# Two-bank maxima and single-bank scores in the first layer's attention

## The diff under test

One VectorE operation now reduces two heads' maxima from two adjoining banks; two such double banks serve in turn, for the turns also. The scores go to three single banks in turn, each head with its own exponential and its own semaphore count. The value products move from behind the third maximum of a step to behind its first pair. The branches for a causal layer, which the first layer does not take, are gone.

```diff
-    BANKS = 3
-    TURN = GH
+    SIDES, PAIRS = 2, 2
+    BANKS, S_BANKS = 2, 3
+    S_BATCH = PER_BATCH * GH
+    TURN = PAIRS
...
-        ps_s = psum(f"d{l}_ps_s", 4)
-        ps_m = [psum(f"d{l}_ps_m{i}") for i in range(BANKS)]
+        ps_s = [psum(f"d0_ps_s{i}") for i in range(S_BANKS)]
+        ps_m = [psum(f"d0_ps_m{i}", PAIRS) for i in range(BANKS)]
...
+        def s_item(b, offset, h):
+            nb, g, kb, _, _ = at(b, offset)
+            place = GH * (TPB * g + kb) + h
+            if place >= S_BANKS:
+                free = S_BATCH * nb + place - S_BANKS + 1
+            else:
+                free = S_BATCH * (nb - 1) + max(p for p in range(S_BATCH) if p % S_BANKS == place) + 1
+            return S_BATCH * nb + place, place % S_BANKS, free
...
-                    for pair in range(2):
+                    for h in range(GH):
...
-                            act.activation(
-                                probs[:, offset % PROBS, 2 * pair:2 * pair + 2, 0:wide],
-                                pair_scores(kb, pair),
-                                ACT.Exp, scale=L.scale).then_inc(exps, 1)
-                        if pair == 0 and kb == LAG and inside(u - 1, UNITS):
+                            act.activation(probs[:, offset % PROBS, h, :], ps_s[r][:, :], ACT.Exp, scale=L.scale
+                                           ).then_inc(exps, 1)
+                        if h == 1 and kb == LAG and inside(u - 1, UNITS):
...
-                                dve.tensor_reduce(maxima[:, h, qb:qb + 1], ps_m[r][:, :], AX.X, ALU.max
-                                                  ).then_inc(drained, 1)
+                            dve.tensor_reduce(maxima[:, SIDES * pair:SIDES * (pair + 1), qb],
+                                              ps_m[r][:, :].rearrange("p (h n) -> p h n", h=SIDES),
+                                              AX.X, ALU.max).then_inc(drained, 1)
...
-                    wait(pe, exps, exps_before(kb, n, pair))
...
+                    for side in range(SIDES):
+                        number, r, free = s_item(b, offset, SIDES * pair + side)
+                        wait(pe, exps, free)
+                        h = SIDES * pair + side
+                        pe.matmul(ps_s[r][:, :], k[g][0:M_ROW + 2, h, kb * P:(kb + 1) * P], q[g][0:M_ROW + 2, h, :],
+                                  start=True, stop=True).then_inc(s_mm, 1)
...
                     scores(b, offset, 0)
                     for_maxima(b, offset, 0)
+                    with_v(b, offset - LAG)
                     scores(b, offset, 1)
                     for_maxima(b, offset, 1)
-                    for_maxima(b, offset, 2)
-                    with_v(b, offset - LAG)
-                    for_maxima(b, offset, 3)
```

More of the change, by code:

```diff
@@ L1259, in attend @@
 def attend(nc, L, w):
-    l = L.index
     UNITS = BATCH * GROUPS
@@ L1273, in attend @@
     RUNS = [part_runs([pair[i] for pair in L.products]) for i in range(2)]
-    USED = len(L.products) * ROW
-    causal = l == 1
-    LEAD = 2 * TPB if causal else 2 * TPB - 1
-    BANKS = 3
-    TURN = GH
-    TURN_AT, LOAD_AT = (0, 0) if causal else (1, 2)
-    LAG = 2 if causal else 1
+    SIDES, PAIRS = 2, 2
+    LEAD = 2 * TPB - 1
+    BANKS, S_BANKS = 2, 3
+    S_BATCH = PER_BATCH * GH
+    TURN = PAIRS
+    TURN_AT, LOAD_AT, LAG = 1, 2, 1
     PROBS = 4
@@ L1285, in attend @@
         S = lambda name: L.semaphore(f"d_{name}")
[L1286 to L1296, removed]
-        ps_s = psum(f"d{l}_ps_s", 4)
-        ps_m = [psum(f"d{l}_ps_m{i}") for i in range(BANKS)]
-        ps_o = psum(f"d{l}_ps_o")
+        q = [sb(f"d0_q{g}", [P, GH, SEQ], F32R) for g in range(GROUPS)]
+        k = [sb(f"d0_k{g}", [P, GH, SEQ], F32R) for g in range(GROUPS)]
+        v = sb("d0_v", [P, GROUPS, TPB, GH, VC])
+        probs = sb("d0_probs", [P, PROBS, GH, SEQ])
+        maxima = sb("d0_maxima", [P, GH, TPB])
+        m_parts = sb("d0_m_parts", [P, 2, GH, TPB])
+        mT = sb("d0_mT", [2 * GH * TPB, 2, P])
+        o = sb("d0_o", [P, SEQ])
+        inv = sb("d0_inv", [P, 2, TPB, GH])
+        out = sb("d0_out", [P, TPB, P])
+        ps_s = [psum(f"d0_ps_s{i}") for i in range(S_BANKS)]
+        ps_m = [psum(f"d0_ps_m{i}", PAIRS) for i in range(BANKS)]
+        ps_o = psum("d0_ps_o")
         qk_in = [S(f"qk_in{g}") for g in range(GROUPS)]
@@ L1307, in attend @@
         s_mm, exps, pv, o_copied, o_inv = S("s_mm"), S("exps"), S("pv"), S("o_copied"), S("o_inv")
-        minus_one, o_zero, selected = S("minus_one"), S("o_zero"), S("selected")
-        tile_rows = sb(f"d{l}_rows", [P, 2, 2, ROW_W])
-        index = sb(f"d{l}_index", [P, 2, 2], I32)
+        minus_one, o_zero = S("minus_one"), S("o_zero")
+        tile_rows = sb("d0_rows", [P, 2, 2, ROW_W])
+        index = sb("d0_index", [P, 2, 2], I32)
         row_in = [S(f"row_in{i}") for i in range(2)]
@@ L1316, in attend @@
         dispatched = S("dispatched")
-        dispatch_pool, dispatch_act, dispatch_pe, dispatch_dve = dispatch(L, w, sb, ps_m[0], ps_m[1], dispatched)
+        dispatch_pool, dispatch_act, dispatch_pe, dispatch_dve = dispatch(
+            L, w, sb, ps_m[0][:, 0:SEQ], ps_m[1][:, 0:SEQ], dispatched)
         LOADS = len(RUNS[0]) + len(RUNS[1]) + 1
@@ L1342, in attend @@
         for n in range(-LEAD, STEPS + TPB):
-            for h in range(GH):
+            for pair in range(PAIRS):
                 if 0 <= n + LEAD < STEPS:
-                    items[n, h] = len(items)
+                    items[n, pair] = len(items)
             if (n % TPB == TURN_AT and 0 <= n // TPB + 1 < UNITS) or (n % TPB == LAG + 1 and 0 <= n // TPB - 1 < UNITS):
@@ L1432, in _ @@
                 for g in range(3):
-                    if USED < M_ROW:
-                        sp.wait_ge(cleared, 2 * (1, 2, GROUPS)[g])
+                    sp.wait_ge(cleared, 2 * (1, 2, GROUPS)[g])
                     load(0, g)
@@ L1442, in _ @@
                 dispatch_pool(pool)
[L1444 to L1447, removed]
+                for g in range(GROUPS):
+                    pool.memset(k[g][0:M_ROW, :, :].bitcast(F32), 0.0).then_inc(cleared, 1)
+                    pool.memset(q[g][0:M_ROW, :, :].bitcast(F32), 0.0).then_inc(cleared, 1)
                 pool.memset(tile_rows[:, :, :, :], 0.0).then_inc(rows_zero, 1)
@@ L1476, in step @@
                 def step(b, offset):
[L1477 to L1484, removed]
+                    nb, g, kb, _, u = at(b, offset)
                     if kb >= TPB - 2 and inside(u, UNITS):
@@ L1497, in step @@
                     _, _, kb, n, u = at(b, offset)
-                    for pair in range(2):
+                    for h in range(GH):
                         if inside(n, STEPS):
-                            act.wait_ge(s_mm, 2 * n + pair + 1)
+                            number, r, _ = s_item(b, offset, h)
+                            act.wait_ge(s_mm, number + 1)
                             wait(act, pv, n - PROBS + 1)
-                            wide = SEQ - first(kb)
-                            act.activation(
-                                probs[:, offset % PROBS, 2 * pair:2 * pair + 2, 0:wide],
-                                pair_scores(kb, pair),
-                                ACT.Exp, scale=L.scale).then_inc(exps, 1)
-                        if pair == 0 and kb == LAG and inside(u - 1, UNITS):
+                            act.activation(probs[:, offset % PROBS, h, :], ps_s[r][:, :], ACT.Exp, scale=L.scale
+                                           ).then_inc(exps, 1)
+                        if h == 1 and kb == LAG and inside(u - 1, UNITS):
                             act.wait_ge(pv, TPB * u)
@@ L1524, in step @@
                     mb, mg, qb, m, mu = at(b, offset + LEAD)
-                    for h in range(GH):
+                    for pair in range(PAIRS):
                         if inside(m, STEPS):
-                            number, r = item(b, offset, h)
-                            if qb == 0 and h == 0:
+                            number, r = item(b, offset, pair)
+                            if qb == 0 and pair == 0:
                                 wait(dve, m_split, mu)
[L1531 to L1538, removed]
-                                dve.tensor_reduce(maxima[:, h, qb:qb + 1], ps_m[r][:, :], AX.X, ALU.max
-                                                  ).then_inc(drained, 1)
+                            dve.wait_ge(filled, number + 1)
+                            dve.tensor_reduce(maxima[:, SIDES * pair:SIDES * (pair + 1), qb],
+                                              ps_m[r][:, :].rearrange("p (h n) -> p h n", h=SIDES),
+                                              AX.X, ALU.max).then_inc(drained, 1)
                     if qb == TPB - 1 and inside(m, STEPS):
-                        dve.wait_ge(drained, item(b, offset, GH - 1)[0] + 1)
+                        dve.wait_ge(drained, item(b, offset, PAIRS - 1)[0] + 1)
```

(17 more changed lines are left out.)

## The computation

```python
q = jnp.einsum('bnhe,ei->bnhi', q, Wp)
k = jnp.einsum('bnhe,ei->bnhi', k, Wp)
scores = jnp.einsum('bnhi,bmhi->bnhm', q, k) / math.sqrt(D)
attn = jax.nn.softmax(scores, axis=-1)
out = jnp.einsum('bnhm,bmhe->bnhe', attn, v).reshape(Bb, Nn, E)
```

## The kernel as it stood

| what | value |
|---|---|
| time, median of 3 runs | 3103.35 us (3100.64 to 3106.88) |
| profiled execution: its time, its span | 3101.58 us, 3099.7 us |
| PE busy from 300 to 500 us, and its clock | 192.47 us, 1.00 |
| DVE, ACT busy from 300 to 500 us | 172.98 us, 123.79 us |
| maxima (L1539) from 280 to 960 us | 820 (16 in a unit) |
| starts of the value products (L1628) of four steps | 700.26, 703.30, 706.92, 710.08 us |

### Its profile

One profiled execution on the slowest core, in us unless ns is written; L12 is line 12 of the kernel. 1 busy time (PEld: TensorE's weight loads), 2 busy tenths in 40 slices (PEclk: granted clock), 3 DMA queues, 4 the chain that ended last, 5 costly groups with the idle time before them and its releaser, 6 DMA issues. The chain is left out here.

```text
span 3099.7 us, 62557 instructions
## 1 busy us (share of the span) xinstructions
PE 2692.3 (87%) x15886; PEld 1845.8 (60%) x15886; DVE 1991.1 (64%) x4849; ACT 1378.8 (44%) x2189; POOL 1117.8 (36%) x1622
## 2 busy tenths in 40 slices
PE   3649999999999779999572899999999997999985
PEld 2424545545545369999561555555555555999974
DVE  2688888888888513221375778888788884333327
ACT  1316666666666512222350455545455554444431
POOL 1031111111111235540012566666666664554100
PEclk9969999999999989999755899999999999999995
DMA  6934444444444376662591777777777774777439
GB/s 221 272 79 72 71 75 70 72 67 74 71 74 71 72 254 213 212 192 71 165 297 47 166 173 168 173 171 173 171 173 167 174 173 129 228 230 225 127 94 281
DMA packets 517053, 465.58 MB, mean 150 GB/s; under 512 B 118416, under 2 KB 376304, under 8 KB 514672
## 3 DMA queue, kind: packets, MB, share of 16 engines
q1 hardware_dynamic: 471120, 396.42, 54.3%
q0 software_dynamic: 20000, 55.68, 5.0%
q10 hardware_dynamic: 25856, 12.59, 1.4%
HBM read 221.14 MB, written 115.41 MB: 109 GB/s over the span
## 5 line engine op out<-in xcount | busy, mean ns | idle before, releaser
L1539 DVE TENSOR_REDUCE d_maxima<-d_ps_m 128x1 f32<-128x512 f32 x1024 | 676.2, 688 | 106.3 <-PE d_ps_m L1612 96.3
L1504 ACT ACTIVATE d_probs<-d_ps_s 128x1024 f32<-128x1024 f32 x512 | 503.7, 1022 | 368.9 <-PE d_ps_s L1593 368.9
L2169 ACT ACTIVATE d_probs<-d_ps_s 128x512 f32<-128x512 f32 (+1 forms) x704 | 371.7, 562 | 412.0 <-PE d_ps_s L2369 404.1
L1612 PE MATMUL d_ps_m<-d_k,d_q 96*128 96x512 f32 x1024 | 397.6, 432 | 19.8 <-DVE d_ps_o L1520 19.3
L1018 PEld LDWEIGHTS c_ps_y<-c_down,c_hT 128*128 128x128 f32 x3328 | 404.7, 192 | 10.9
L1018 PE MATMUL c_ps_y<-c_down,c_hT 128*128 128x128 f32 x3328 | 405.5, 275 | 0.0
L1007 PE MATMUL c_ps_h<-c_xT,c_up 128*128 128x256 f32 x1664 | 399.8, 384 | 0.0
L1042 POOL DMA_INDIRECT routed<-c_y,c_tags x288 | 277.3, 963 | 286.7 <-DVE c_y L1117 213.3
L1472 POOL DMA_INDIRECT slots_in<-d_rows,d_index x128 | 124.0, 969 | 691.0 <-DMA d_rows<-xn 632.0
L1612 PEld LDWEIGHTS d_ps_m<-d_k,d_q 96*128 96x128 f32 x1024 | 195.9, 191 | 275.8 <-DVE d_maxima L1539 220.9
L2369 PE MATMUL d_ps_s<-d_qk 98*128 98x512 f32 (+3 forms) x1024 | 331.8, 376 | 31.0 <-DMA d_qk<-d_mT 30.9
(11 more groups left out here) (292 smaller groups left out, 3494.0 us busy)
## 6 DMA issues: line engine op xcount, KB each, us to landing
d_qk<-d_parts SPq DMA_DIRECT2D x768, 128.0 KB
c_down<-in_down SPq DMA_DIRECT2D x152, 256.0 KB, 2.9
d_x<-d_x_parts SPq DMA_DIRECT2D x192, 128.0 KB, 2.4
c_up<-in_up SPq DMA_DIRECT2D x76, 258.0 KB, 2.7
c_up<-in_up SPq DMA_DIRECT2D x76, 256.0 KB, 2.7
c_rows<-slots_in SPq DMA_DIRECT2D x144, 132.0 KB, 2.6
d_q<-q SPq DMA_DIRECT2D x128, 128.0 KB
d_rows<-xn SPq DMA_DIRECT2D x256, 64.0 KB, 2.4
```

Source lines behind the costliest of these rows:

```text
L1504: act.activation(probs[:, offset % PROBS, 2 * pair:2 * pair + 2, 0:wide], pair_scores(kb, pair), ACT.Exp, scale=L.scale).then_inc(exps, 1)
L1539: dve.tensor_reduce(maxima[:, h, qb:qb + 1], ps_m[r][:, :], AX.X, ALU.max).then_inc(drained, 1)
L1612: mm = pe.matmul(bank[:, 0:wide], q[g][0:M_ROW, h, qb * P:(qb + 1) * P], k[g][0:M_ROW, h, 0:wide], start=True, stop=True)
L2169: act.activation(probs[kb][:, i * heads:(i + 1) * heads, :], ps_s[r][:, 0:heads * wide].rearrange("p (h n) -> p h n", h=heads), ACT.Exp, s ...
```

## On the chip

Run time went up by 5.1%.

The changed kernel takes 3260.24 us (median of 4 runs, 3257.88 to 3263.53) against 3102.51 us before, a ratio of 1.0507 with a 95% interval of 1.0489 to 1.0525: it is slower by 157.7 us. The profiled execution took 3257.88 us, with a span of 3256.0 us.

A forecast was written before the change was run, and what follows sets the result against it. TensorE was taken to set the pace, busy 192.5 of 200 us. About 1.1 us for the copy and 0.75 + 0.45 us at the turns, together 2.3 us for each of 64 units, made 147 us more: 3250 us, range 3185 to 3295.

The forecast's parts named there:

- TensorE sets the pace, and what VectorE saves is off the path: First attention: TensorE busy 192.5 of 200 us; VectorE's wider reductions save some 0.3 us a step, off the path.
- The value products wait longer for ScalarE's copy of the output bank: Each unit's second step: copy ends near 2.54 us, products could start at 0.92; stall about 1.7 us, step some 1.1 longer.
- Each turn (a transpose through the maxima's banks) makes the next pair of maxima reuse the bank filled just before: After each turn item: two double banks force reuse, the reduction needs about 1.5 us; adds about 0.75 + 0.45 us.
- The way to a faster kernel: If VectorE's releases really hold TensorE's weight loads: 0.2 us saved in each of 256 steps, copy hidden, 3052 us; faster 0.07.

## Afterwards

### Why the prediction was right in sum, and where its terms were off

It forecast 3250 us within 3185 to 3295, and 3260.24 us came. A unit, below, is one sequence and four heads, in four steps; there are 64 of them.

**The main cause is the new place of the value products in TensorE's order**, behind the first pair of maxima of a step instead of behind the third of four maxima. In each unit TensorE now waits 1.1 us for ScalarE's copy of the output bank, and 0.75 and 0.41 us for reductions of VectorE. With the value products put back behind the second pair of maxima, and the double banks, wide reductions and single score banks all kept, the kernel took 3090.85 us; with the products moved early in the old kernel, banks unchanged, it took 3254.42 us against 3103.67. The direction and the mechanism were as forecast. The terms were not all sized well:

- *TensorE sets the pace, and what VectorE saves is off the path.* Confirmed. A reduction over two banks took 1225 ns, against the estimate of 1.22 us and two of 688 before. Yet a step without a copy or a turn took 3.06 us after and 3.04 us before. The Trainium skill, Advanced Engine Details and Errata, section TRN2 Errata, names large tiles and one instruction over several PSUM banks as ways around the memory latency that shows between instructions of VectorE and ScalarE; the trace agrees on the cost, 151 ns saved per pair of heads (2 x 688 - 1225), and shows that it bought nothing where TensorE was the limit.
- *The value products wait longer for ScalarE's copy of the output bank, some 1.1 us more a step.* The wait was there, 1.11 us recorded instead of 0.43 to 0.51, but the term was too large: that step grew by 0.58 us, from 3.61 to 4.19. The failed step is the estimate that the copy ends 2.54 us after the step's first score, with 0.75 us until the exponentials start and 1.79 us for two of them and the copy. It ended 2.09 us after (715.70 against 713.61 in the trace). The exponentials started 0.51 us after the score, at 714.12, as each now waits for its own score alone; 0.67 to 0.74 us is what the old exponential over a pair of scores needed. And two exponentials and the copy took 1.58 us, because they overlap. The Trainium skill, ScalarE: Activation LUTs, section What ACT_TABLE_LOAD costs, says that consecutive activations overlap by about 93 ns; two such overlaps make an estimated 0.19 us, and the trace comes near: 1.79 - 1.58 = 0.21 us. With the copy moved ahead of its step's exponentials the changed kernel took 3196.43 us, so this wait is worth 63.8 us; the 0.58 us that the change added make 37 us of it.
- *Each turn (a transpose through the maxima's banks) makes the next pair of maxima reuse the bank filled just before, for 0.75 + 0.45 us.* The recorded waits are 0.75 and 0.41 us, as forecast, but the two steps grew by 1.00 and 0.67 us, to 4.16 us each. The failed step is the cover: the turn and two scores were counted as 0.75 and 1.0 us of the reduction's 1.5 us, which is their length by the profile (0.73 and 1.07 us), and more than they cost where nothing waits. The profile counts a matmul as busy for about 0.40 us, though the next one normally starts 0.23 us later, so some 0.17 us of lost issue lies under "busy" ahead of each wait; and behind it a pair spans 0.73 us instead of 0.63, with its weight load no longer ahead of it. With these two, 0.75 and 0.41 us become 1.02 and 0.68 us. With the turn ahead of the second pair of maxima the changed kernel took 3157.4 us: these waits are worth 102.8 us.
- *Not foreseen.* The numbering of the three score banks starts anew with each sequence. A sequence has 64 score items, so its last one and the next one's first share a bank, and TensorE waits 0.47 us for an exponential just issued. That interval was 3.78 us instead of 3.06; for 15 boundaries that is about 11 us (7 by the recorded wait). No run changes the numbering; with the value products put back behind the second pair of maxima this wait was gone too. With the 2.27 us that every unit grew by, 145 us in 64 units, the sum is 156 us of the 157.7 measured.
- *The way to a faster kernel, that VectorE's releases held TensorE's weight loads.* It does not hold: in the changed kernel's plain step the loads wait for VectorE no more, and the step is no shorter. The loads behind the value products still show 0.86 us of idle time, now put down to issue or to ScalarE: most of that time lies under the value products, which TensorE is busy with. The two matmuls behind them span 0.73 us in place of 0.63, so some 0.1 us a step may lie there; no run tests it.

The oversized copy term and the undersized turn terms cancelled, 0.58 + 1.67 us measured in a unit against 1.1 + 1.2 forecast. That the total of 147 us came near 157.7 is luck to that extent; the wait between sequences, which the sum lacked, brought some 11 us more.

### What to carry to other kernels

When an instruction is moved on the engine that sets the pace, follow each of its waits to the new place: what it used to hide behind, and which fill-and-reuse of a buffer it used to stand between. The Trainium skill, Perfetto Trace Analysis, section Optimization Strategy, reads a gap that repeats on the engine that should be saturated as a possible lack of buffers; here two double banks do look short, but a mere reordering with the same banks, the value products back behind the second pair of maxima, took all of TensorE's recorded waits away (3090.85 us), so try the order first. To price a new wait, compare the intervals between like instructions, not the idle time alone.

### What was not expected of the hardware

A recorded wait of TensorE cost more than its length, 0.25 us more at each turn of the changed kernel, and 0.2 to 0.3 us more in the old kernel with the early products, where waits of 0.3 us lengthened steps by 0.59 and 0.52 us (a plain step of that kernel grew too, by 0.12). Part of it is the weight load, which starts with the matmuls behind a gap and not ahead of them: two such matmuls spanned 0.73 us, in the running stream 0.63 us. In the old kernel with the early products the granted clock also fell to 0.50 for some 3 us in nine of 64 units, behind the 1.3 us wait for the copy, which cost 13 to 14 us; the same wait in the other units, and those of 1.1 us in the changed kernel, brought no fall from 300 to 1000 us.
